# Attention with its scores computed transposed, the softmax sums on another engine, and projections dealt between the score and value products

## What was changed

The keys become the stationary operand of the scores, so that a fill holds two blocks of 128 keys on the partitions, each with the 256 queries of the group along the row. ScalarE copies a fill to SBUF and adds the mask as its bias, VectorE takes an elementwise maximum over the eight fills, TensorE turns its two blocks and, after a reduction and a multiplication with the identity, broadcasts the maximum by a product with ones. VectorE subtracts it in four steps of 128x1024 and ScalarE takes four exponentials. GpSimd adds the eight probability tiles, and a product with ones broadcasts the sum. The 32 transposes are gone. The split tiles of the probabilities are a ring of four where they were three. The eight value fills now lie between and behind the scores of the first group, halves of key fills between the value products, and the output products among them; the order of weight loads and splits follows.

```diff
-            def scores(h, between=None):
-                pe.wait_ge(k_lo, CH * h + CH)
...
-                        split3(pe, A[u % 3][:, :], [((a.q_hi[:, j, :], a.q_lo[:, j, :]), (a.k_hi[:, at], a.k_lo[:, at]))],
-                               True, True).then_inc(scores_filled, 1)
-            def turn_probs(h, r):
...
-                for q in range(2):
-                    for j in range(2):
-                        s = (2 * r + q) * P
-                        mm = pe.transpose(A[r % 3][:, (2 * q + j) * P:(2 * q + j + 1) * P], a.p[:, j, s:s + P],
-                                          t.ident[:, :])
-                mm.then_inc(pt_filled, 1)
+            def scores(h, fills):
+                for u in fills:
...
+                    for q in range(2):
+                        s = slice((2 * u + q) * P, (2 * u + q + 1) * P)
+                        mm = split3(pe, A[u % 3][:, q * 2 * SEQ:(q + 1) * 2 * SEQ],
+                                    [((a.k_hi[:, s], a.k_lo[:, s]),
+                                      (a.q_hi[:, :, :].rearrange("p j s -> p (j s)"), a.q_lo[:, :, :].rearrange("p j s -> p (j s)")))],
+                                    True, True)
+                    mm.then_inc(scores_filled, 1)
+            def turn_max(h):
+                pe.wait_ge(max_step, GR * h + GR)
                 for j in range(2):
...
+                    mm = pe.transpose(A[2][:, j * SEQ:(j + 1) * SEQ], a.acc[:, j * SEQ:(j + 1) * SEQ], t.ident[:, :])
+                mm.then_inc(norm_moved, 1)
+            def broadcast_max(h):
+                pe.wait_ge(norm_made, MADES * h + DIAG)
+                pe.matmul(A[0][:, 0:2 * SEQ], t.ones[:, :], a.rb[:, :], start=True, stop=True).then_inc(norm_moved, 1)
+            def broadcast_sum(h):
+                pe.wait_ge(sum_step, GR * h + GR)
+                pe.matmul(A[2][:, 0:2 * SEQ], t.ones[:, :], a.acc[:, 0:2 * SEQ], start=True, stop=True).then_inc(norm_moved, 1)
# ScalarE
+            def copy_scores(h, fills):
...
+                    for q in range(2):
...
+                        ins = act.activation(prob(u)[:, at], A[u % 3][:, at], ACT.Identity, bias=a.mask_bias[:, n:n + 1])
+            def exp(h, k):
+                act.wait_ge(shifted, CH * h + k + 1)
+                act.activation(prob(2 * k, 2), prob(2 * k, 2), ACT.Exp, scale=SCALE).then_inc(exp_done, 1)
# VectorE
+            def shift(h, k):
+                dve.wait_ge(mb_ready, h + 1)
+                blocks = prob(2 * k, 2).rearrange("p (i s) -> p i s", i=4)
+                dve.tensor_tensor(blocks, blocks, bc(a.rb[:, :].rearrange("p (i s) -> p i s", i=1), 1, 4),
+                                  ALU.subtract).then_inc(shifted, 1)
# GpSimd
+            def add_probs(h, groups):
+                for k in groups:
+                    pool.wait_ge(exp_done, CH * h + k + 1)
+                    for r in ((1,) if k == 0 else (2 * k, 2 * k + 1)):
...
+                        pool.tensor_tensor(a.acc[:, :], prob(0) if r == 1 else a.acc[:, :], prob(r), ALU.add).then_inc(sum_step, 1)
# TensorE, the first group of a turn
-                scores(first)
-                project_k(second, range(3))
-                weigh_values(first, between=lambda: project_k(second, (3,)), turning=after == KVH)
-                scores(second, between=lambda: project_out(first, 0))
+                scores(first, (0, 1, 2))
+                project_v(p, 0, (0,))
+                scores(first, (3, 4))
+                project_v(p, 0, (1,))
...
+                for f in range(2, FILLS):
+                    project_v(p, f)
+                    if f == 2:
+                        turn_max(first)
+                    if f == 3:
+                        broadcast_max(first)
...
+                for r in range(4):
+                    weigh_values(first, (r,))
+                    project_k(second, r // 2, (r % 2,))
```

More of the change, by code:

```diff
@@ L236, in _ @@
                 turning = after == KVH
+                load_wk(after)
+                if p:
+                    load_wo(2 * first)
+                if after == HEADS:
+                    sp.wait_ge(wk_lo, HEADS)
+                    sp.wait_ge(wv_lo, HEADS)
+                    sp.dma_start(a.kv_nat[:, :, :, :].rearrange("p w k d -> p (w k d)"), Wo[(UNITS - 1) * P:UNITS * P, :]).then_inc(last_loaded, 16)
+                load_wo(2 * first + 1)
+                load_wv(after + 1)
                 if turning:
@@ L439, in _ @@
             act.activation(a.psum[:, 0:1], t.eps[:, 0:1], ACT.Exp)
-            v_steps(0)
             for p in range(PAIRS_OF_HEADS):
                 first, second, after = 2 * p, 2 * p + 1, 2 * p + 2
[L443 to L447, removed]
-                hi_q(second)
[L449 to L455, removed]
+                copy_scores(first, range(3))
+                if p:
+                    hi_ot(first - 1)
+                copy_scores(first, (3, 4, 5))
+                hi_v(p, 0)
+                copy_scores(first, (6, 7))
+                hi_v(p, 1)
+                hi_v(p, 2)
+                copy_max(first)
+                exp(first, 0)
+                hi_v(p, 3)
+                exp(first, 1)
+                hi_wk(second)
+                hi_p(first, (0,))
+                if p:
+                    hi_wo(2 * first - 1)
+                exp(first, 2)
+                hi_v(p, 4)
+                hi_p(first, (1,))
+                exp(first, 3)
+                hi_p(first, (2,))
+                hi_v(p, 5)
+                hi_p(first, (3,))
+                hi_q(second)
+                hi_v(p, 6)
+                hi_wo(2 * first)
+                hi_v(p, 7)
+                hi_p(first, (4, 5))
+                hi_k(second, (0,))
+                hi_p(first, (6, 7))
+                hi_k(second, (1,))
+                hi_wv(after)
+                hi_k(second, (2, 3))
                 hi_wk(after)
-                hi_wv(after)
                 if after == HEADS:
@@ L461, in _ @@
                     act.activation(wo_split(LAST, True), a.kv_nat[:, :, :, :].rearrange("p w k d -> p (w k d)"), ACT.Copy).then_inc(last_hi, 1)
-                softmax(second, 0)
-                hi_wo(2 * first + 1 if after < HEADS else LAST - 1)
-                softmax(second, 1)
+                    hi_wo(2 * first + 1)
+                copy_scores(second, range(3))
+                hi_ot(first)
                 if after == KVH:
-                    for i in range(EARLY_TURNS - 2, SB - 2):
+                    hi_ctx(1, 0)
+                    copy_scores(second, (3,))
+                    hi_ctx(1, 1)
+                    copy_scores(second, (4,))
+                    hi_ctx(1, 2)
+                    copy_scores(second, (5, 6, 7))
+                    hi_ctx(1, 3)
+                    hi_wo(2 * first + 1)
+                    copy_max(second)
+                    hi_ctx(1, 4)
+                    exp(second, 0)
+                    hi_ctx(1, 5)
+                    hi_p(second, (0, 1))
+                    for k in range(1, CH):
+                        hi_ctx(1, 2 * k + 4)
+                        exp(second, k)
+                        hi_ctx(1, 2 * k + 5)
+                        hi_p(second, (2 * k, 2 * k + 1))
+                    for i in range(12, SB):
@@ L467, in _ @@
                         hi_ctx(1, i)
-                    hi_p(second, range(2))
-                    for i in range(SB - 2, SB):
-                        hi_ctx(1, i)
+                    hi_q(after)
+                    hi_k(after)
                 elif after < HEADS:
-                    hi_k(after, range(3))
-                    hi_p(second, range(2))
-                    hi_k(after, (3,))
+                    copy_scores(second, (3, 4))
+                    hi_k(after, (0,))
+                    copy_scores(second, (5, 6, 7))
@@ new lines, in _ @@
+                    hi_wo(2 * first + 1)
+                    copy_max(second)
+                    exp(second, 0)
+                    hi_k(after, (1,))
+                    hi_p(second, (0, 1))
+                    exp(second, 1)
+                    hi_p(second, (2,))
+                    hi_k(after, (2,))
+                    hi_p(second, (3,))
+                    exp(second, 2)
+                    hi_p(second, (4, 5))
+                    exp(second, 3)
+                    hi_k(after, (3,))
@@ L475, in _ @@
+                    hi_q(after)
+                    hi_p(second, (6, 7))
+                else:
+                    copy_scores(second, range(3, GR))
+                    hi_wo(2 * second)
+                    copy_max(second)
+                    for k in range(CH):
+                        exp(second, k)
+                        hi_p(second, (2 * k, 2 * k + 1))
                 if after < HEADS:
-                    hi_q(after)
-                    hi_p(second, range(2, 4))
                     hi_wv(after + 1)
-                    hi_p(second, range(4, GR))
@@ L587, in lo_p, with find_max @@
-            def lo_p(h, groups, turning=False):
```

(205 more changed lines are left out.)

364 lines of the change are left out of this document (137 added, 227 removed).

## The program it belongs to

```python
q = (text_hidden @ Wq).reshape(B, T_text, 16, 128).transpose(0, 2, 1, 3)       # B=2, T_text=128
k = (vision_tokens @ Wk).reshape(B, T_vis, 8, 128).transpose(0, 2, 1, 3)       # T_vis=2048, width 512
v = (vision_tokens @ Wv).reshape(B, T_vis, 8, 128).transpose(0, 2, 1, 3)
k = jnp.repeat(k, 2, axis=1)
v = jnp.repeat(v, 2, axis=1)
scores = jnp.einsum('bhtd,bhsd->bhts', q, k) / scale
scores = jnp.where(mask, scores, -jnp.inf)
attn = jnp.nan_to_num(jax.nn.softmax(scores, axis=-1), nan=0.0)
out = jnp.einsum('bhts,bhsd->bhtd', attn, v)
out = out.transpose(0, 2, 1, 3).reshape(B, T_text, 16 * 128)
x = x + out @ Wo                                                              # Wo: 2048 x 1024
```

## The kernel as it stood

| | |
|---|---|
| time, median of three | 2024.25 us |
| profiled execution | 2023.75 us, span 2021.8 us |
| TensorE busy | 1941.7 us (96%) |
| VectorE busy | 1250.4 us (62%) |
| ScalarE busy | 899.3 us (44%) |
| GpSimd busy | 877.2 us (43%) |
| ScalarE, 128x256 out of a bank (L1711) | 368 ns each |
| ScalarE, 128x1024 in SBUF (L1606) | 1057 ns each |
| VectorE, 128x1024 subtraction in SBUF (L1610) | 1188 ns each |
| VectorE, 128x512 subtraction out of a bank (L590) | 687 ns each |

### Profiler output for the unedited kernel

How to read it: one execution, slowest core, us unless ns; L and a number is a source line. 1 busy time by engine, 2 the same in 40 slices (tenths; PEclk the granted TensorE clock), 3 DMA queues, 4 the chain that set the end, 5 groups by cost and what they waited for, 6 DMA issues and landing times. The chain is left out here.

```text
span 2021.8 us, 35206 instructions
## 1 busy us (share of the span) xinstructions
PE 1941.7 (96%) x13398; PEld 1789.4 (89%) x13398; DVE 1250.4 (62%) x2224; ACT 899.3 (44%) x1364; POOL 877.2 (43%) x448
## 2 busy tenths in 40 slices
PE   7999999789999996899999989999999999999998
PEld 6989889578989976899999888999999999999998
DVE  5353443445454466787887877666666666666664
ACT  4343443334343453555555544444444444444442
POOL 0111112011111222656555555666666666666664
PEclk9999999989999998999999989999999999999999
DMA  7311111211101123445488389999999999999990
GB/s 224 100 32 43 37 37 45 71 58 39 51 27 37 43 83 89 125 141 146 139 184 203 82 160 181 181 188 196 183 191 192 187 192 191 187 189 194 186 183 21
DMA packets 336309, 254.55 MB, mean 126 GB/s; under 512 B 52389, under 2 KB 327143, under 8 KB 336137
## 3 DMA queue, kind: packets, MB, share of 16 engines
q1 hardware_dynamic: 336136, 252.25, 59.9%
HBM read 251.14 MB, written 1.05 MB: 125 GB/s over the span
## 5 line engine op out<-in xcount | busy, mean ns | idle before, releaser
L1610 POOL TENSOR_TENSOR f_w_lo<-f_wt,f_w_hi 128x1024 fp32r<-128x1024 f32 x198 | 537.1, 2713 | 312.4 <-ACT f_w_hi L1606 308.3
L70 PE MATMUL bank<-t_xn_hi,f_w_hi 128*128 128x256 f32 (+1 forms) x2120 | 599.2, 283 | 7.6 <-DVE f_w_lo L1222 2.6
L71 PE MATMUL bank<-t_xn_lo,f_w_hi 128*128 128x256 f32 (+1 forms) x2120 | 595.8, 281 | 0.0
L72 PE MATMUL bank<-t_xn_hi,f_w_lo 128*128 128x256 f32 (+1 forms) x2120 | 595.6, 281 | 0.0
L70 PEld LDWEIGHTS bank<-t_xn_hi,f_w_hi 128*128 128x128 f32 (+1 forms) x2120 | 402.6, 190 | 14.5 <-issue 2.8
L71 PEld LDWEIGHTS bank<-t_xn_lo,f_w_hi 128*128 128x128 f32 (+1 forms) x2120 | 402.5, 190 | 5.1
L72 PEld LDWEIGHTS bank<-t_xn_hi,f_w_lo 128*128 128x128 f32 (+1 forms) x2120 | 402.1, 190 | 0.0
L1606 ACT ACTIVATE f_w_hi<-f_wt 128x1024 fp32r<-128x1024 f32 x297 | 314.0, 1057 | 81.0 <-DVE f_wt L1596 80.9
L1596 DVE STREAM_TRANSPOSE f_wt<-f_nat 128x512 f32<-128x512 f32 x396 | 245.7, 678 | 0.0
L1795 DVE TENSOR_TENSOR f_sgc<-bank,r_comb 128x256 f32<-128x256 f32 x99 | 42.0, 424 | 257.8 <-ACT bank L1711 253.3
L1711 ACT ACTIVATE bank<-bank 128x256 f32<-128x256 f32 x99 | 36.4, 368 | 336.8 <-PE bank L72 336.7
(11 more groups left out here) (304 smaller groups left out, 4160.7 us busy)
## 6 DMA issues: line engine op xcount, KB each, us to landing
f_nat<-in_L_ffn_w SPq DMA_DIRECT2D x352, 256.0 KB, 6.7
f_rows<-in_L_attn_in_proj_w SPq DMA_DIRECT2D x264, 128.0 KB, 2.9
m_nat_c<-in_L_attn_out_proj_w SPq DMA_DIRECT2D x32, 512.0 KB, 4.1
f_cols<-in_L_ffn_w SPq DMA_DIRECT2D x32, 512.0 KB, 11.4
f_rows<-in_L_ffn_w SPq DMA_DIRECT2D x32, 512.0 KB, 11.4
a_w_nat<-in_L_xattn_Wo SPq DMA_DIRECT2D x31, 512.0 KB, 3.7
f_cols<-in_L_ffn_w SPq DMA_DIRECT2D x32, 384.0 KB, 8.4
f_nat<-in_L_ffn_shared_w SPq DMA_DIRECT2D x44, 256.0 KB, 6.6
```

The lines of the kernel that those rows point to most:

```text
L70: pe.matmul(out, sh, mh, start=first and i == 0, stop=False)
L71: pe.matmul(out, sh, ml, start=False, stop=False)
L72: mm = pe.matmul(out, sl, mh, start=False, stop=last and i == n - 1)
L1610: return eng.tensor_tensor(f.w_lo[:, at.par, w, :], f.wt[:, at.par, w, :], f.w_hi[:, at.par, w, :].bitcast(F32), ALU.subtract)
```

## Forecast, written ahead of the run

The prediction took TensorE to bound the attention: 2024 us before, less 42 us of TensorE work, plus 18 us of new gaps, gives 2000 us, range 1978 to 2030 us.

## Measured

The kernel now needs 5.6% more time.

The changed kernel takes 2135.84 us (median of four runs, 2134.19 to 2137.32) against 2023.22 us for the kernel before in the same runs: a ratio of 1.0558, 95% interval 1.0544 to 1.0571, so it is slower by 112.6 us. The first matmul of the mixer, behind the attention, starts at 884.3 us of the span where it started at 777.9 us: 106.4 us of the loss lie in the attention.

What follows compares the result with a forecast made beforehand.

Steps and rivals of the forecast that it cites:

- TensorE bounds the attention: Attention loop: TensorE is busy for 79.45 of an 80 us turn, so its own time and any gap count.
- TensorE loses 42 us of work: TensorE in attention: 56 us of transposes go; scores add 3 us, new transposes and a product with ones 11 us.
- Each other engine stays near 50 us of work in a turn of about 75: VectorE, ScalarE and GpSimd in the attention loop: each near 50 us per turn of about 75, none the bound on average.
- New gaps of 2 to 3 us a turn: TensorE in the attention loop: longer chains add gaps of 2 to 3 us a turn, 20 us in all, summed as 18.
- a value bank: First group of a turn: a value fill may wait for a bank whose readers stand in line behind exponentials; no separate size.
- The price of the new operations: Per group: four VectorE subtractions of 1.19 us, eight GpSimd additions of up to 1.3 us; no new probability split price.
- The clock: TensorE's granted clock in the attention: the prediction gave no term for it.
- The way to the other side: GpSimd additions and late-freed value banks make gaps 7 us a turn, 56 us in all: 2038 us; chance of slower 0.23.

## Review

### Why the prediction was wrong

The prediction was 2000 us, faster by about 1%; the change took 2135.84 us, 112.6 us slower than before. The main cause is the sum of the probabilities on GpSimd. Its additions read SBUF while VectorE's new operations read two SBUF tiles each, so that the two wait for one another, and they fill GpSimd's queue ahead of the weight splits. With two value splits moved forward in the queues of ScalarE and VectorE and whole additions, the kernel took 2133.33 us. With the same order and the additions cut from 512 columns to 8 it took 2036.35 us, 97 us less. The order alone gave back at most 8 us, in the best of the orders tried. Replacing each addition by three memsets, which occupy GpSimd for about as long and read nothing, gave back 26 to 48 us depending on the order: that is the reading. The rest hangs on GpSimd's time and on the order together and can't be dealt out further, as each wait that is taken away uncovers another that was nearly as late. The additions are not the only ones that read: with them cut, a shift of VectorE still took 3.37 us beside GpSimd's split of a weight, and what that costs was not tried.

- **TensorE bounds the attention, so a gap costs its full length.** Right: before, it was busy for 81.06 of a turn's 81.6 us.
- **TensorE loses 42 us of work, since 32 transposes a group go and the scores cost the same in either form.** Right in direction, a little too large. At the full clock a turn of the change has 77.11 us of TensorE work against 81.06 before, 3.95 us less; eight turns make 32 us.
- **Each other engine stays near 50 us of work in a turn of about 75, so none becomes the bound on average.** Near for ScalarE (46.5 us), high for GpSimd (40.5 us), low for VectorE (61.3 us). It was the wrong measure: the new work stands in a chain, maximum, shift, exponential, split, with TensorE waiting at its end.
- **New gaps of 2 to 3 us a turn.** This is the step that failed. The prediction says 20 us in all and adds up 18; the gaps of a turn grew by 12.7 us (from 0.54 to 13.25), about 100 us in eight turns. The places were named: in one turn TensorE waited 7.1 us for value splits, 4.4 us for probability splits and 0.4 us for the sum. The longest of these waits, 5.7 us, was for a value bank, as the prediction had feared; but ScalarE had read that bank, behind an exponential, 3.1 us before the wait ended, and the end stood in VectorE's queue, behind a shift of 2.29 us and a probability split of 1.75 us. Moving the value splits forward took most of that wait away (56.9 us in all fell to 15.5), but only to show GpSimd's weight split up to 4.9 us late behind it.
- **The price of the new operations.** A reason why that term was too small. The prediction took 1.19 us for a shift and up to 1.3 us for an addition, and gave the probability split no new price (0.69 us before). In the change they took 1.52, 1.65 and 1.29 us on the mean. The source of the probability split moved from a bank to SBUF, and the prediction did not ask what else reads SBUF at that moment.
- **The clock.** The sum had no term for it. With gaps of up to 5.7 us in a turn the mean granted clock fell from 1.00 to 0.93; with the additions cut and the value splits forward, where the gaps of a turn were pieces of 1.4 us or less, it was 1.00 again. The lower clock cost 4.9 us a turn (82.05 - 77.11 us for the same matmuls).

The turn adds up: -3.95 us of work, +12.7 us of gaps and +4.9 us of clock are +13.7 us. Eight turns like this one would make 110 us, as an estimate; the attention as a whole lost 106.4 of the 112.6 us. The way to the other side that the prediction named, gaps of 7 us a turn and 2038 us, had the right places, a little over half the size, and no clock. Even with the additions cut and the values forward the kernel stays 0.6% above the kernel before: 5 us of small gaps take the 3.95 us of saved work back. Which other order, or which other engine for the sum, would bring a gain was not tried.

### What to carry to other kernels

When work moves from a bank to SBUF tiles, or onto GpSimd, price it beside what the other of the two engines does at that time: a VectorE operation with two SBUF inputs and a GpSimd operation that reads SBUF ran one behind the other here, 0.69 us against up to 2.26 us for the same subtraction. Where TensorE is busy for 99% of a turn, compare the new chain's length with the work behind which it is put, not the engines' shares; and when one long wait is removed and the time does not move, look for the next one, which had been hidden behind it. A gap costs more than its length if the granted clock falls with it: here 4.9 us a turn beside 12.7 us of gaps.

### What was not expected of the hardware

- GpSimd is stretched as well: its subtraction of a 128x512 key weight took 1295 ns before and 1873 ns in the change.
- Memsets of GpSimd do not hold VectorE up: with three memsets in place of each addition, all 16 shifts of 128x1024 in two turns took 1.21 to 1.23 us, those beside memsets too; in the change one beside additions took 2.30 us. The Trainium skill, page "SBUF — State Buffer", section "SBUF: two separate sides", has a VectorE operation with two SBUF inputs held up only against a GpSimd operation that reads SBUF; by these times the trace agrees.
- VectorE's reciprocal of 128x256 elements took 1745 ns, four times the 425 ns of an elementwise maximum of that size of two tiles in SBUF (2.1 us for five of them).
